# Graph network layers on 8 cores: tile groups of 4 and 4, chain buffers twice, adjacency in the order of the filter units

## The chip, the cores and the metric

One Trainium2 chip, all 8 cores, each with 16 of the 128 graphs and no traffic between cores. The metric is the device time in microseconds of the slowest core. All numbers are float32.

## The reference, cut to what matters

Four layers, each with a layer norm ahead and a residual: a continuous-filter convolution, a hyperbolic attention, a normalised graph convolution, a message passing layer. Per graph there are 64 nodes of 128 features and an adjacency of 64 x 64.

```python
# layer 0: filters from the edge lengths
h = relu(layernorm(x))
g = exp(coeff * (adj[..., None] - offsets)**2)            # 64 gaussians for each pair
Wf = (ssp(g @ W1.T + b1) @ W2.T + b2) * adj[..., None]    # ssp: softplus - ln 2
y = einsum('bjf,bijf->bif', h @ Wa.T, Wf * adj[..., None])
x = x + ssp(y @ Wd1.T + bd1) @ Wd2.T + bd2
# layer 1: attention in the Poincare ball
h = mobius_add(mobius_matvec(W, relu(layernorm(x))), bias)        # then projected
x_loc = logmap(h[:, :, None], h[:, None, :])                      # for each pair
att = sigmoid(silu([x_self, x_loc] @ w1.T + b1) @ w2.T + b2)      # for each pair
s = sum_j(att * x_loc * adj)
t = silu([x_self, s] @ mlp_w1.T + mlp_b1) @ mlp_w2.T + mlp_b2 + x_self
x = x + expmap0(silu(logmap0(expmap(t, h))))
# layer 2
h = relu(layernorm(x)); x = x + (d_norm * adj * d_norm.T) @ h @ W + b
# layer 3
h = relu(layernorm(x))
m = (adj.T @ (h @ Ws)) / max(deg, 1) + h @ Wr
x = x + [h, m] @ W_upd
```

## The kernel before

**Tiles and stages.** Two graphs fill the 128 partitions and make a tile; a core has 8 tiles. The first stage works on pairs: each tile has 4096 pair columns per graph, cut into 8 filter units of 512 columns. A unit is eight matmuls that make the filters' inner layer (`filters`, L771, token F), a softplus on ScalarE (`softplus`, E), two batches of eight matmuls for the second layer (`messages`, M), two products with node features on VectorE (`product`, P), and for every two units a batch of selector matmuls that sums over j (`sums`, S). ScalarE makes the gaussians of a tile in two passes, squares (token S on ScalarE) and exp (G), in halves of a tile; tile 0 in three pieces, the first two of 1024 columns. The adjacency comes from DRAM with every row broadcast to 64 partitions; a piece takes its columns from both halves of a row, and the units alternate between the halves (`part` in `filters`).

**Groups and chains.** After the sums over j of a tile everything is a function of the node. It is done for a group of tiles at a time, in four chains of dependent steps that run over TensorE, ScalarE, VectorE, GpSimd and DMA. The groups have 4, 3 and 1 tiles (`SIZES`). The chains are named by letter and group (a0, b0, c0, d0, a1 and so on):

- a, `lead`: end of layer 0, layer norm, mobius product, up to `h`. 73 VectorE steps, most on one number for each node and tile (`b_small`, 128 x 4 numbers), some on 128 numbers a tile.
- b, `pair`: per pair of nodes the coefficients `U` and `VP`, and two wide projections of `h` per two tiles (`r0`, `r1`) that are written to DRAM (`hw`) by SyncE (L534). Then SyncE writes U (L538), places v in `BY_I` (eight issues, L544) and U in `BY_J` (four, L552).
- attention of a group: SyncE loads the node rows of a tile from `hw` (`load_rows`, token R, 16 issues a tile, L516 and L519); GpSimd multiplies `BY_I` with `BY_J` (`outer`, O, two a batch, L675); TensorE makes a quarter tile of pairs (`inputs`, I, 32 matmuls, L836); ScalarE applies silu in two halves (`silu`, T, L1095); TensorE takes the dot product with the attention vector (`dots`, D, L855). An input batch waits for the silu of the batch two halves back, as PSUM holds six banks of them. At a group's end ScalarE takes tanh of the dots (`weights`, Z, L1104), SyncE sends them through DRAM to `f_pat` (L560, L566).
- c, `mix`: weighted sums over neighbours, two-layer network, back out of the ball, to the new x. 76 VectorE steps, the first (L1606) waits for `f_pat`. The last makes x (L1724).
- d, `last`: layers 2 and 3. 27 VectorE steps; the last matmuls go per two tiles as well (`p0`, `p1`). Then SyncE stores the group's x.

All chains share one PSUM bank (`FILL_BANK`), so a matmul of any chain waits until the one before it has been read out.

**The order.** Each engine runs one list of turns written out in `ORDER`, by tokens: one turn is one step of a stream, `M*2` two of them. An engine takes its turns strictly in this order, and a turn that waits holds all that follow. The token K on TensorE is a filler, one matmul of 512 columns on constants whose result nobody reads (`keep_busy`, L867); it is recorded as two matmuls.

**Buffers of the chains.** `bXC`, `bSQ`, `bHT`, `bMX` (128 numbers a tile) and `BS` are shared by lead and pair of all groups, so group g's centring waits for the `hw` writes of the group before: `before(V, d_hw, g * 64)`.

Of the kernel before, what the change touches and what calls it, by code (L numbers as in the profile page):

```python
# [36 lines left out]
GROUPS = len(SIZES)  # L37
FIRST = tuple(sum(SIZES[:g]) for g in range(GROUPS))
GT = max(SIZES)
COLS = GT * P  # L40
# [61 lines left out]
    "act": (  # L102
# [6 lines left out]
    "dve": (  # L109
# [108 lines left out]
def write_program(nc, ctx, t, out):  # L218
# [27 lines left out]
    adj_pairs = t["adj"].rearrange("b i j -> b (i j)")  # L246
# [16 lines left out]
    for pack, names in enumerate(PACK_COLS):  # L263
        for k, name in enumerate(names):
# [20 lines left out]
            for buf in (G[2][:, 0:PAIRS // 2], G[2][:, PAIRS // 2:PAIRS], PRS[:, 0:PAIRS // 2])]  # L285
# [10 lines left out]
    bXC, bSQ, bHT, bMX = (sb("b_" + n, [P, GT, P]) for n in ("xc", "sq", "ht", "mx"))  # L296
    by, ba, bden, bn, bq, bm, bT, boy, bz = (sb("b_p" + n, [P, GT, NODES]) for n in
                                            ("y", "a", "den", "n", "q", "m", "t", "oy", "z"))
# [9 lines left out]
    BS = sb("b_small", [P, len(B_ROWS), GT])  # L308
# [57 lines left out]
    def of_group(g, *bufs):  # L366
        return [buf[:, 0:SIZES[g]] for buf in bufs]
# [102 lines left out]
    def sp_program():  # L470
# [4 lines left out]
        def load_first_adj(at):  # L475
            part = slice(at, at + 1) if at < 2 else slice(2, 4)
            for graph in range(2):
                src = adj_pairs[graph:graph + 1, :].rearrange("b (h q x) -> b h q x", h=2, x=BANK)[:, :, part]
                to = G[0][halves[graph], :].rearrange("p (h q x) -> p h q x", h=2, x=BANK)[:, :, part]
                shape = [NG, 2, part.stop - part.start, BANK]  # L480
                if at < 2:
                    SP.dma_start(to.rearrange("p h q x -> p h (q x)"), src.rearrange("b h q x -> b h (q x)")
                                 .broadcast_to([NG, 2, BANK])).then_inc(s_adj_first[at], 16)
                else:
                    SP.dma_start(to.rearrange("p h q x -> p h (q x)"), src.rearrange("b h q x -> b h (q x)")
                                 .broadcast_to([NG, 2, 2 * BANK])).then_inc(s_adj[0], 16)
# [38 lines left out]
        def pair(g):  # L525
# [6 lines left out]
            for u, buf in enumerate((bXC, bSQ)):  # L532
                for n in range(2):
                    SP.dma_start(d["hw_t"][u][n][:, nodes, :], buf[:, 0:size]).then_inc(d_hw, 16)  # L534
# [75 lines left out]
    def gp_program():  # L610
# [73 lines left out]
        def lead(g):  # L684
            (sq,), sB = of_group(g, bSQ), sB_of(g)
            yield
            GP.wait_ge(i_hb, 3)
            if g == 0:
                GP.wait_ge(d_later, 16 * len(later_weights))
            GP.wait_ge(b["c1"], g + 1)  # L690
            GP.tensor_tensor(sq, row(rows["hb"], g), of_nodes(sB("c2")), ALU.mult).then_inc(b["hc"], 1)
            GP.wait_ge(b["hc"], g + 1)
            yield

        def pair(g):
            num, sB = numbers("pair", g), sB_of(g)
            pden, py, pm, poy, pT, vt = of_group(g, bden, by, bm, boy, bT, VT)
# [70 lines left out]
    def pe_program():  # L768
        reached, met = [0], [0]

        def filters(n):  # L771

            tile, s = n // PARTS, n % PARTS
            part = s // 2 + s % 2 * (PARTS // 2)
            if n in (0, 2, 4):
                PE.wait_ge(s_gauss, 1 + n // 2)
            if tile and s < 2:
                PE.wait_ge(s_gauss, 2 * tile + s + 2)
            before(PE, s_ssp, n - 1)
# [1164 lines left out]
```

## Time and profile before

| | us |
|---|---|
| runs | 516.24, 477.98, 481.07 (median 481.07) |
| profiled execution | 480.94 |
| its span (slowest core, first to last instruction) | 479.1 |
| spans of the eight cores | 468.8 to 479.1, median of each die 473.0 and 472.0 |
| busy in the span: TensorE, VectorE, ScalarE, GpSimd | 394.7, 273.3, 309.9, 89.3 |

The profile is one execution on the slowest core; times are from the start of its span. Matmuls overlap and their ends are modelled, so a busy TensorE is not one at its peak. The clock that TensorE was granted is given as a share of 2.4 GHz: 1.00 is the full clock, 0.50 is 1.2 GHz. The time that counts lies 1.8 us above the span.

### The profile page before, as it was taken

How to read it: one execution, taken by the hardware profiler on the slowest of the kernel's cores; microseconds unless marked ns; L12 is line 12 of the kernel's file. 1: busy time of each engine (PE TensorE's matmuls, PEld its weight loads, DVE VectorE, ACT ScalarE, POOL GpSimd, SP SyncE). 2: the span in 40 equal slices, each digit the busy share in tenths (PEclk: the TensorE clock that was granted, in tenths of full speed). 3: DMA queues.
4: the chain of work that ended last, by engine and by line, in shares of the span. 5: the costliest groups of instructions: out<-in, count | busy, mean ns of one | idle time of the engine just before them, and what ended most of it. 6: DMA issues, size and time to landing. Idle time of an engine off the chain costs nothing.

```text
span 479.1 us, 11153 instructions; the slowest of 8 cores (468.8 to 479.1 us)
## 1 busy us (share of the span) xinstructions
PE 394.7 (82%) x4350; PEld 262.1 (55%) x4350; DVE 273.3 (57%) x940; ACT 309.9 (65%) x406; POOL 89.3 (19%) x145
## 2 busy tenths in 40 slices
PE   6598999999999999999999778865779505956635
PEld 2265677766768586777767744433345204624322
DVE  5046543533425446787794679574735843387773
ACT  1778689749857898864454588785937931662331
POOL 4014010010000000012002409503623123421110
PEclk9588999999999999999999999998879955879967
DMA  7980976208071080002002656352640342000000
GB/s 95 242 204 24 218 170 137 41 1 176 1 155 25 1 176 1 3 1 82 9 14 61 120 94 86 84 90 56 100 81 1 72 74 49 3 24 24 1 16 7
DMA packets 31316, 33.82 MB, mean 71 GB/s; under 512 B 10144, under 2 KB 28192, under 8 KB 30368
## 3 DMA queue, kind: packets, MB, share of 16 engines
q1 hardware_dynamic: 31264, 33.11, 34.8%
q8 instruction: 35, 0.57, 0.5%
q14 instruction: 17, 0.14, 0.1%
HBM read 29.17 MB, written 3.67 MB: 69 GB/s over the span
## 4 chain that ended last, share of the span: by engine, by line
PE 62%; DVE 12%; ACT 8%; DMA 7%; SPq 5%; issue 5%; POOL 1%; DVEq 0%; ACTq 0%; POOLq 0%
PE PS L794 26%; PE PS L782 13%; PE PS L817 6%; PE PS L836 4%; ACT f_h L1095 3%; DMA f_gauss<-in_adj 3%; PE PS L879 2%; PE PS L855 2%; DMA f_prod<-hw_d 2%; DMA att_d<-a_att 2%; DVE f_small L1302 2%; DVE f_small L1306 2%; SPq L516 1%; SPq L519 1%; ACT L1064 1%
## 5 line engine op out<-in xcount | busy, mean ns | idle before, releaser
L794 PEld LDWEIGHTS PS<-w_pack,f_h 128*128 128x128 f32 x1024 | 122.2, 193 | 43.5 <-issue 32.0
L1791 DVE TENSOR_TENSOR f_prod<-PS,f_rf 128x512 f32<-128x512 f32 x128 | 87.8, 689 | 91.6 <-PE PS L794 85.0
L794 PE MATMUL PS<-w_pack,f_h 128*128 128x128 f32 x1024 | 136.7, 284 | 2.2 <-ACT f_h L1086 1.6
L1086 ACT ACTIVATE f_h<-PS,w_pack 128x1024 f32<-128x1024 f32 x64 | 70.4, 1112 | 39.9 <-PE PS L782 36.7
L1095 ACT ACTIVATE f_h<-PS,w_pack 128x1024 f32<-128x1024 f32 x64 | 68.3, 1112 | 26.9 <-PE PS L836 25.3
L782 PE MATMUL PS<-f_gauss,w_pack 64*64 64x512 f32 x512 | 70.9, 640 | 6.6 <-ACT f_gauss L1080 6.6
L1064 ACT ACT_TABLE_LOAD x46 | 59.0, 1283 | 1.5 <-PEq L1936 0.7
L675 POOL TENSOR_TENSOR f_gauss<-a_by_i,a_by_j 128x256 f32<-128x256 f32 x64 | 39.4, 642 | 47.9 <-DMA a_by_j<-u_d 29.3
L836 PE MATMUL PS<-f_gauss 32*128 32x128 f32 x768 | 31.5, 306 | 19.2 <-ACT f_h L1095 8.6
L836 PEld LDWEIGHTS PS<-f_gauss 32*128 32x128 f32 x768 | 27.1, 208 | 33.1 <-issue 22.0
L855 PE MATMUL PS<-f_h,w2sel 128*32 128x512 f32 x256 | 34.9, 626 | 5.1 <-ACT f_h L1095 4.9
L1074 ACT ACTIVATE f_gauss<-f_gauss,c_off 128x2048 f32<-128x2048 f32 (+1 forms) x17 | 32.1, 1895 | 7.3 <-DMA f_gauss<-in_adj 7.3
L817 PE MATMUL PS<-f_prod,f_sel 128*32 128x128 f32 x1024 | 34.0, 275 | 0.0
L649 POOL COPY f_sel<-f_at 64x64 f32<-64x64 f32 x16 | 4.8, 301 | 150.8 <-PE PS L817 150.2
L1080 ACT ACTIVATE f_gauss<-f_gauss 128x2048 f32<-128x2048 f32 (+1 forms) x17 | 30.4, 1807 | 0.2
L817 PEld LDWEIGHTS PS<-f_prod,f_sel 128*32 128x32 f32 x1024 | 26.8, 110 | 3.3 <-issue 0.8
L867 PE MATMUL PS<-less 128*128 128x512 f32 x46 | 26.5, 702 | 2.3 <-ACT f_h L1095 1.3
L782 PEld LDWEIGHTS PS<-f_gauss,w_pack 64*64 64x64 f32 x512 | 14.8, 136 | 20.8 <-issue 15.3
L1111 ACT ACTIVATE f_gauss<-PS 128x512 f32<-128x512 f32 (+2 forms) x15 | 6.8, 452 | 22.9 <-PE PS L873 15.0
L1302 DVE TENSOR_TENSOR b_small<-b_small 128x3 f32<-128x3 f32 (+7 forms) x93 | 19.1, 206 | 2.8
L1306 DVE SCALAR_TENSOR_TENSOR b_small<-b_small 128x3 f32<-128x3 f32 (+4 forms) x72 | 14.9, 207 | 2.5
L867 PEld LDWEIGHTS PS<-less 128*128 128x128 f32 x46 | 9.7, 230 | 9.2 <-issue 6.3
(246 smaller groups left out, 424.8 us busy)
## 6 DMA issues: line engine op xcount, KB each, us to landing
f_gauss<-in_adj SPq DMA_DIRECT2D x14, 1024.0 KB, 12.2
f_gauss<-hw_d SPq DMA_DIRECT2D x96, 64.0 KB
f_prod<-hw_d SPq DMA_DIRECT2D x32, 64.0 KB
f_gauss<-in_adj SPq DMA_DIRECT2D x4, 256.0 KB, 11.0
f_gauss<-in_adj SPq DMA_DIRECT2D x2, 512.0 KB, 9.8
att_d<-a_att SPq DMA_DIRECT2D x3, 256.0 KB, 2.4
x<-in_x_lanes SPq DMA_DIRECT2D x2, 256.0 KB, 3.9
f_at<-in_adjT_rows SPq DMA_DIRECT2D x2, 256.0 KB, 17.6
```

Of the source, the lines that this page charges most:

```text
L675: GP.tensor_tensor(OUTER[s % OUTER_BUFS][:, j], by_i.unsqueeze(3).broadcast_to(shape), BY_J[:, 2 * k:2 * k + 2, tile, j, :].unsqueeze(2).b ...
L782: last = PE.matmul(pre(n)[half, graph, :], W1two[halves[graph], half], G[tile % G_BUFS][halves[graph], part * BANK:(part + 1) * BANK], sta ...
L794: last = PE.matmul(post(m)[:, b_of * P:(b_of + 1) * P], H[n % H_BUFS][:, graph, b_of * P:(b_of + 1) * P], W["W2T"][:], start=True, stop=True)
L817: last = PE.matmul(to[rows_of(c)], SEL[tile % SEL_BUFS][:, graph, 4 * batch + 16 * half + b_of, :], PR[m % PR_BUFS][:, b_of, :], start=Fal ...
L836: last = PE.matmul(PS[:, (4 * s + c) % IN_BANKS, (2 * j + u) * P:(2 * j + u + 1) * P], ROWS[n][rows_of(c), 2 * k + u, j, :], OUTER[s % OUT ...
L855: last = PE.matmul(PS[part:part + 32, Z_BANK, :].rearrange("p (b x) -> p b x", b=2), w2sel[:, 32 - lane:64 - lane], SI[(2 * s + h) % SI_BU ...
L867: PE.matmul(PS[:, 4 * reached[0] % IN_BANKS, :], less[:], less[:].unsqueeze(1).broadcast_to([P, 4, P]), start=True, stop=True)
L1064: A.preload_act_table_set(name)
L1074: A.activation(pairs, pairs, ACT.Square, bias=cols["off"][:]).then_inc(s_diff, 1)
L1086: A.activation(H[n % H_BUFS][:], pre(n), ACT.Softplus, bias=cols["b1"][:]).then_inc(s_ssp, 1)
L1095: A.activation(SI[p % SI_BUFS], PS[:, first:first + 2, :].rearrange("p b n -> p (b n)"), ACT.Silu, bias=cols["att_b1"][:]).then_inc(s_silu, 1)
L1791: V.tensor_tensor(PR[m % PR_BUFS], post(m).rearrange("p (b f) -> p b f", b=4), rf, MU).then_inc(s_prod, 1)
```

## The change

Groups of 4 and 4 tiles. The four wide buffers and the small numbers of the chains exist twice (`LEADS`, `BS`), for even and odd groups, and the centring waits for the `hw` writes of the group two back. On the host the adjacency is laid out in the order of the filter units, so that a unit reads the columns of its own number, the halves of a tile are contiguous, and so are the first pieces; the second wait for gaussians moves from unit 1 to unit 4 of a tile. `ORDER` is new on all five engines; there are 90 fillers in place of 16. The wide pair buffers are still shared by both groups (`PAIRED`).

```diff
-SIZES = (4, 3, 1)
+SIZES = (4, 4)
+HELD = [max(SIZES[0::2]), max(SIZES[1::2])]
...
-    bXC, bSQ, bHT, bMX = (sb("b_" + n, [P, GT, P]) for n in ("xc", "sq", "ht", "mx"))
+    LEADS = [[sb(f"b_{n}{k}", [P, size, P]) for n in ("xc", "sq", "ht", "mx")] for k, size in enumerate(HELD)]
-    BS = sb("b_small", [P, len(B_ROWS), GT])
+    BS = [sb(f"b_small{k}", [P, len(B_ROWS), size]) for k, size in enumerate(HELD)]
...
+    FIRST_PIECES = (slice(0, 2 * BANK), slice(2 * BANK, 4 * BANK), slice(4 * BANK, PAIRS))
     def piece(tile, at):
-        pairs = G[tile % G_BUFS][:].rearrange("p (h q x) -> p h q x", h=2, x=BANK)
+        pairs = G[tile % G_BUFS]
         if tile:
-            return pairs[:, at]
-        return pairs[:, :, at] if at < 2 else pairs[:, :, 2:]
+            return pairs[:, at * PAIRS // 2:(at + 1) * PAIRS // 2]
+        return pairs[:, FIRST_PIECES[at]]
...
         def filters(n):
-            part = s // 2 + s % 2 * (PARTS // 2)
-            if tile and s < 2:
-                PE.wait_ge(s_gauss, 2 * tile + s + 2)
+            if tile and s in (0, PARTS // 2):
+                PE.wait_ge(s_gauss, 2 * tile + (s > 0) + 2)
...
-            before(V, d_hw, g * 64)
+            before(V, d_hw, (g - 1) * 64)
...
+    in_units = arrays["adj"].reshape(ALL_GRAPHS, 2, PARTS // 2, BANK).transpose(0, 2, 1, 3)
```

Of the new order, the parts that matter most. SyncE, after its loads (before, then after):

```diff
-b0*4 R*4 b1 R b1*3 c0 R*2 b2 R c1 b2*3 M c2 d0 d1 d2
+b0 R*2 b0*3 R*2 c0 b1 R b1*3 R M R*2 c1 d0 d1
```

The start on TensorE, ScalarE (I is a step of the input features there, whose first two are the squares of the two halves) and VectorE (X is a step of the features):

```diff
-pe  F X M F X*2 M F M X M*2 F*2 X F M X
+pe  X F M*2 X*2 F X F M*2 F*2 X F M F M X*2
-act I S G S G I E I E S E G I E*2 S
+act I S G I S G E I S E G E*2 I E*3
-dve X*4 P*3 X*2 P*2
+dve X*5 P*2 X P*3
```

The end of TensorE's list, from the last filter unit on, in the new kernel (I, D and M in turn, with the steps of the chains between):

```diff
+F M*2 S M c0 M*2 S M*3 I M S*2 I D a1 I a1 D I a1 K D I a1 D I a1 D I
+a1 D I K*2 D I D I D I D K I D K I D I D b1 I D b1 I b1 D*2 b1 K*2 b1 K*36 I*2 D I D I c0 D I D I c0 D I
+D I D c0 I c0 I D*2 K I D I D I D I K D K I D I D*2 K c1 K*10 c1 K c1*3 K*2 d0*2 K*6 d0 K d0*4 K*8 d1 K d1
+K*6 d1 K d1*2 K d1 K d1*5
```

In the other lists of the new kernel: GpSimd `b0*3 c0 O*6 Z O*7 a1 Z O*3 b1*3 Z O c0 O*7 b1 O*5 c0`; ScalarE `E*3 T c0 T Y T*2 a1 T a1 T*3 a1 T a1 T*2 a1*2 T*5 a1 T a1 T*11 b1 T*2 b1*2 T*2 b1 Z b1*3 T*7 c0 T*4 c0`; VectorE `b1*24 c0 b1*23 c0 b1 c0 b1*2 c0*18 b1 c0*55 d0*2 c1 d0`, so that the first three steps of c0 stand inside b1.

## Rows read from the trace of the kernel before

**Rows 1.** Table by stage: stretch, length, busy PE, PEld, DVE, ACT, POOL, clock, DMA, GB/s.
```profile
0.00:49.90 49.90, 38.35 (x236) 22.45 (x237) 22.22 (x56) 33.19 (x29) 12.34 (x22) 0.79 0.72 146
49.90:278.70 228.80, 225.21 (x2665) 164.64 (x2664) 127.28 (x309) 161.82 (x171) 18.36 (x32) 1.00 0.34 72
278.70:330.10 51.40, 40.25 (x629) 21.40 (x629) 34.65 (x105) 43.73 (x56) 19.07 (x30) 1.00 0.52 84
330.10:427.30 97.20, 60.34 (x723) 35.65 (x723) 55.40 (x291) 56.94 (x105) 32.46 (x50) 0.77 0.28 51
427.30:479.10 51.80, 30.50 (x106) 17.98 (x106) 33.80 (x182) 14.23 (x49) 7.08 (x11) 0.83 0.05 17
```

**Rows 2.** One line's instructions: duration in ns (min/median/max), first and last start.
```profile
L1104 ACT ACTIVATE a_att<-PS,c_att_b x6: 466/470/475, 329.2 to 426.8; 128x256 f32<-128x256 f32 x6
```

**Rows 3.** Timeline: start, duration, instruction; last copy of sums, mix chain's first step.
```profile
278.38 0.28 ACT L1274 ACTIVATE f_y<-PS 128x128 f32<-128x128 f32 x1
...
336.25 0.50 DVE L1606 SCALAR_TENSOR_TENSOR f_pam<-f_pat,f_pam 128x128 f32<-128x128 f32 x2 [2.83 <-DMA f_pat<-att_d]
```

**Rows 4.** Timeline of the start: first piece on ScalarE, second half's transposes on TensorE.
```profile
13.15 1.15 ACT L1074 ACTIVATE f_gauss<-f_gauss,c_off 128x1024 f32<-128x1024 f32 x1 [5.58 <-DMA f_gauss<-in_adj]
...
38.38 1.07 PE L1024 MATMUL PS<-ident,f_gauss 128*128 128x128 f32 x4 [2.39 <-DVE f_gauss L1306]
```

**Rows 5.** TensorE groups from 247 to 266 us: first and last of a1's seven.
```profile
L879 PE MATMUL PS<-w_pack,b_ht 128*128 128x128 f32 x6 | 0.9, 292 | 0.0
...
L873 PE MATMUL PS<-ident,f_y 128*128 128x128 f32 x3 | 0.5, 273 | 0.0
```

**Rows 6.** Timeline: the first inputs on TensorE; two of SyncE's row loads.
```profile
272.19 1.17 PE L836 MATMUL PS<-f_gauss 32*128 32x128 f32 x32 [1.80 <-issue]
...
312.99 0.93 SPq L519 DMA_DIRECT2D f_gauss<-hw_d  x2
```

**Rows 7.** Timeline of b1: second wide matmul, U, first outer product after it.
```profile
305.71 0.70 PE L895 MATMUL PS<-w_pack,b_ht 128*128 128x256 f32 x2
...
319.98 0.64 DVE L1306 SCALAR_TENSOR_TENSOR n_u<-b_pm,b_pn 128x192 f32<-128x192 f32 x1
...
331.03 0.64 POOL L675 TENSOR_TENSOR f_gauss<-a_by_i,a_by_j 128x256 f32<-128x256 f32 x1 [10.63 <-DMA a_by_j<-u_d]
```

**Rows 8.** Timeline: two and three fillers in a row at full clock.
```profile
432.11 1.88 PE L867 MATMUL PS<-less 128*128 128x512 f32 x4
...
447.69 2.74 PE L867 MATMUL PS<-less 128*128 128x512 f32 x6
```

**Rows 9.** One line's instructions: the fillers, two records each, over the whole span.
```profile
L867 PE MATMUL PS<-less x46: 592/593/1222, 1.0 to 474.9; 128*128 128x512 f32 x46
```

**Rows 10.** Timeline of TensorE: two undisturbed input batches in a row.
```profile
373.34 1.17 PE L836 MATMUL PS<-f_gauss 32*128 32x128 f32 x32 [0.26 <-ACT f_h L1095]
...
375.83 1.17 PE L836 MATMUL PS<-f_gauss 32*128 32x128 f32 x32 [0.32 <-ACT f_h L1095]
```

**Rows 11.** One line's instructions from 363 to 366 us: squares of four tiles.
```profile
L1116 ACT ACTIVATE f_gauss<-f_gauss x4: 292/294/310, 364.0 to 364.9; 128x128 f32<-128x128 f32 x4
```

**Rows 12.** Timeline: the same steps on four tiles and on one.
```profile
383.45 0.69 DVE L1302 TENSOR_TENSOR h<-h,f_small 128x512 f32<-128x512 f32 x1
...
459.08 0.29 DVE L1302 TENSOR_TENSOR h<-h,f_small 128x128 f32<-128x128 f32 x1
...
438.34 1.13 PE L879 MATMUL PS<-f_gauss,f_sel 128*128 128x128 f32 x8 [2.42 <-DVE x L1779]
...
476.35 0.46 PE L879 MATMUL PS<-f_gauss,f_sel 128*128 128x128 f32 x2 [0.54 <-DVE x L1779]
```

**Rows 13.** Timeline of VectorE: first step of c2, its x, last step of d2.
```profile
436.23 0.93 DVE L1606 SCALAR_TENSOR_TENSOR f_pam<-f_pat,f_pam 128x32 f32<-128x32 f32 x2
...
464.05 0.35 DVE L1724 SCALAR_TENSOR_TENSOR x<-h,f_small,x 128x128 f32<-128x128 f32 x1
...
476.85 0.35 DVE L1779 SCALAR_TENSOR_TENSOR x<-PS,g_small,x 128x128 f32<-128x128 f32 x1 [0.64 <-PE PS L879]
```

More of the change, by code:

```diff
@@ L295, in write_program @@
     X, H1 = sb("x", [P, TILES, P]), sb("h", [P, TILES, P])
-    bXC, bSQ, bHT, bMX = (sb("b_" + n, [P, GT, P]) for n in ("xc", "sq", "ht", "mx"))
-    by, ba, bden, bn, bq, bm, bT, boy, bz = (sb("b_p" + n, [P, GT, NODES]) for n in
-                                            ("y", "a", "den", "n", "q", "m", "t", "oy", "z"))
+    LEADS = [[sb(f"b_{n}{k}", [P, size, P]) for n in ("xc", "sq", "ht", "mx")] for k, size in enumerate(HELD)]
+    PAIRED = [sb("b_p" + n, [P, GT, NODES]) for n in ("y", "a", "den", "n", "q", "m", "t", "oy", "z")]
+    bSQ = LEADS[0][1]
     def node_rows(buf, first=0):
@@ L357, in sB_of @@
     def sB_of(g):
-        return rows_at(BS, B_ROWS, slice(0, SIZES[g]))
+        return rows_at(BS[g % 2], B_ROWS, slice(0, SIZES[g]))
     def sF_of(g):
@@ L364, in sG, with lead_bufs, pair_bufs @@
         return rows_at(GS, G_ROWS, tiles_of(g))
-    def of_group(g, *bufs):
-        return [buf[:, 0:SIZES[g]] for buf in bufs]
+    def lead_bufs(g):
+        return [buf[:, 0:SIZES[g]] for buf in LEADS[g % 2]]
+    def pair_bufs(g):
+        return [buf[:, 0:SIZES[g]] for buf in PAIRED]
     def at_tiles(g, *bufs):
@@ L475, in load_first_adj @@
         def load_first_adj(at):
-            part = slice(at, at + 1) if at < 2 else slice(2, 4)
+            part = FIRST_PIECES[at]
             for graph in range(2):
[L478 to L486, printed above, removed]
+                SP.dma_start(G[0][halves[graph], part], adj_pairs[graph:graph + 1, part].broadcast_to(
+                    [NG, part.stop - part.start])).then_inc(s_adj_first[at] if at < 2 else s_adj[0], 16)
         def load_adj(tile):
@@ L531, in pair @@
             SP.wait_ge(b["rc"], quads_upto(g))
-            for u, buf in enumerate((bXC, bSQ)):
+            for u, buf in enumerate(lead_bufs(g)[0:2]):
                 for n in range(2):
-                    SP.dma_start(d["hw_t"][u][n][:, nodes, :], buf[:, 0:size]).then_inc(d_hw, 16)
+                    SP.dma_start(d["hw_t"][u][n][:, nodes, :], buf).then_inc(d_hw, 16)
             yield
@@ L684, in lead @@
         def lead(g):
-            (sq,), sB = of_group(g, bSQ), sB_of(g)
+            _, sq, _, _ = lead_bufs(g)
+            sB = sB_of(g)
             yield
@@ L696, in pair @@
             num, sB = numbers("pair", g), sB_of(g)
-            pden, py, pm, poy, pT, vt = of_group(g, bden, by, bm, boy, bT, VT)
+            py, _, pden, _, _, pm, pT, poy, _ = pair_bufs(g)
+            vt = VT[:, 0:SIZES[g]]
             yield
@@ L782, in filters @@
                     last = PE.matmul(pre(n)[half, graph, :], W1two[halves[graph], half],
-                                     G[tile % G_BUFS][halves[graph], part * BANK:(part + 1) * BANK],
+                                     G[tile % G_BUFS][halves[graph], s * BANK:(s + 1) * BANK],
                                      start=True, stop=True)
@@ L906, in lead @@
                 PE.wait_ge(i_w3, 2)
+            xc, _, ht, _ = lead_bufs(g)
             PE.wait_ge(s_yev, FIRST[g] + size)
@@ L917, in lead @@
             PE.wait_ge(b["xc"], g + 1)
-            turn(num["t"], g, bXC)
+            turn(num["t"], g, xc)
             yield
             taken(PE, num["t"])
-            per_tile(num["m"], g, lambda k: bHT[:, k, :], lambda k: W["WT"][:])
+            per_tile(num["m"], g, lambda k: ht[:, k, :], lambda k: W["WT"][:])
             yield
@@ L926, in lead @@
             for k in range(size):
-                last = PE.matmul(line(num["d"])[:, k:k + 1], bHT[:, k, :], whb[:], start=True, stop=True)
+                last = PE.matmul(line(num["d"])[:, k:k + 1], ht[:, k, :], whb[:], start=True, stop=True)
             last.then_inc(s_fill, 1)
@@ L932, in pair @@
             num, size = numbers("pair", g), SIZES[g]
+            _, _, ht, mx = lead_bufs(g)
             yield
@@ L940, in pair @@
                 for r in halves:
-                    last = PE.matmul(line(num["g"])[r, k * NODES:(k + 1) * NODES], bHT[:, k, r], bHT[:, k, r],
+                    last = PE.matmul(line(num["g"])[r, k * NODES:(k + 1) * NODES], ht[:, k, r], ht[:, k, r],
                                      start=True, stop=True)
@@ L948, in pair @@
                 for r in halves:
-                    last = PE.matmul(line(num["y"])[r, k * NODES:(k + 1) * NODES], ones[:, 0:NODES], bMX[:, k, r],
+                    last = PE.matmul(line(num["y"])[r, k * NODES:(k + 1) * NODES], ones[:, 0:NODES], mx[:, k, r],
                                      start=True, stop=True)
@@ L953, in pair @@
                 yield
-                two_wide(num[f"r{quad}"], bHT, WrlT[:], part)
+                two_wide(num[f"r{quad}"], ht, WrlT[:], part)
             yield
@@ L1120, in lead @@
             num, sB = numbers("lead", g), sB_of(g)
-            sq, xc, ht, mx = of_group(g, bSQ, bXC, bHT, bMX)
+            xc, sq, ht, mx = lead_bufs(g)
             width = SIZES[g] * P
@@ L1158, in pair @@
             num, sB = numbers("pair", g), sB_of(g)
-            mx, ht, pa, py, poy, pm = of_group(g, bMX, bHT, ba, by, boy, bm)
+            xc, _, ht, mx = lead_bufs(g)
+            py, pa, _, _, _, pm, _, poy, _ = pair_bufs(g)
             yield
@@ L1174, in pair @@
                 filled(A, n)
-                A.activation(bXC[:, part, :], quads(n)[:, 0:part.stop - part.start, 0:P], ACT.Copy).then_inc(b["rc"], 1)
+                A.activation(xc[:, part, :], quads(n)[:, 0:part.stop - part.start, 0:P], ACT.Copy).then_inc(b["rc"], 1)
             yield
@@ L1358, in lead @@
             x, h_ = at_tiles(g, X, H1)
-            xc, sq, mx = of_group(g, bXC, bSQ, bMX)
+            xc, sq, _, mx = lead_bufs(g)
             ts, tt, stt, recip, rsum, series, blend, rsqrt = ops(own_l)
@@ L1486, in pair @@
             num, sB = numbers("pair", g), sB_of(g)
-            pn, pq, pa, py, pden, pz, pT, pm = of_group(g, bn, bq, ba, by, bden, bz, bT, bm)
+            _, sq, _, _ = lead_bufs(g)
+            py, pa, pden, pn, pq, pm, pT, _, pz = pair_bufs(g)
             sF = sF_of(g)
@@ L1529, in pair @@
                 V.wait_ge(b["rc"], quads_upto(g - 1) + quad + 1)
-                V.tensor_tensor(bSQ[:, part, :], quads(n)[:, 0:some, P:2 * P],
+                V.tensor_tensor(sq[:, part, :], quads(n)[:, 0:some, P:2 * P],
                                 cs_all[:, FIRST[g] + part.start:FIRST[g] + part.stop].unsqueeze(2).broadcast_to([P, some, P]),
```

3 lines of the change are left out of this document (2 added, 1 removed), and 49 rows, old and new, of the table ORDER.

## The prediction

> **What bounds the kernel now.** I read the page first: TensorE is busy 82% of the span and carries 62% of the chain that ended last, which would suggest that TensorE is the limit everywhere. The table by stage corrects this [rows 1]. I cut the span at the first sums over j, the last copy of such sums, the end of the first group's attention weights, the end of the last group's, and the end; the cuts are the rows of the first copy and of the six tanh pieces [rows 2, 3]. Up to 278.7 us TensorE is full (225.2 of 228.8 at clock 1.00): filters, messages and sums bound that stage, and whatever else TensorE does there lengthens it. From 278.7 to 330.1 ScalarE is busy 43.7 of 51.4: the silu of the first four tiles, with other chains between. From 330.1 to 427.3 no engine is full (TensorE 60, VectorE 55, ScalarE 57 of 97.2), and the clock is 0.77: this is chain latency, the one-tile group's chains and DMA round trips included. From 427.3 on only chains of dependent small operations run (VectorE 33.8 of 51.8).
>
> So the groups matter in three ways. Chain work on TensorE before 278.7 costs time. After it, what counts is how often a chain's latency lies bare. At the end, the last group's mix and last chains lie bare, and their length grows with that group's tiles: one before, four after. The new order spends in the last stage what it saves in the third.
>
> **The change part by part.** The profiled execution took 480.9 us (median of three runs 481.07), with a span of 479.1, so 1.8 lie around the span. I sum against 479.1.
>
> *Start.* Two terms. The first adjacency pieces become contiguous runs of 1024 numbers; the same bytes move. ScalarE waited 5.58 us for the first piece [rows 4], so the gain is 0 to 5.6; I take 0, since the bytes and the queue's order up to there are the same. The Trainium skill (DMA: Bandwidth & Descriptors, section Specifications) puts the size from which a transfer runs at line rate at 512 B; both layouts are above it, so by that rule this edit is worth nothing, while the row allows up to 5.6. No row of before shows the longer runs under that load, so the trace does not decide yet. Second, on this core TensorE stood 2.39 us for the second half of the features [rows 4], and the clock of the stage was 0.79 [rows 1]. ScalarE now squares that half ahead of the second piece, and VectorE reaches its rsqrt one product sooner. I take -2.5 (range -6 to 0, since the slowest of eight cores may again be one with a bad start).
>
> *Filter stage.* Group 1's lead chain leaves it, as it now has to wait for tile 7's sums. Its TensorE work there is seven groups, 0.9 to 0.5 us each, 5.0 together [rows 5]. One input batch fewer stands ahead of the last sums (1.2), and the first turn of the mix chain comes in (0.7). The stall of 1.80 us ahead of the first inputs [rows 6] goes, as the node rows of tiles 0 and 1 are now sent before group 0's U and v. That puts 32 issues on SyncE's queue, 0.93 us for two [rows 6], 14.9 in all, ahead of the two, eight and four that the outer products need; they lie beside the 28 VectorE steps from the second eviction to U, some of them behind products, and only what outlasts these delays. On GpSimd the first product of group 0's mix chain, which waits for the last filter unit, now stands ahead of all outer products; some eight message batches of 1 us on TensorE cover it. As the first inputs come soon after group 0's U, I book a new wait of 0.9, between 0 and 4. Sum: -5.0 - 1.2 + 0.7 - 1.8 + 0.9 = -6.4.
>
> *Double chain buffers, small-number rows, gauss waits at s = 4 in place of 1.* Nothing: TensorE and ScalarE are already fed in 49.9 to 278.7 [rows 1], and with two groups the second one starts some 20 us after the first one's node rows are written, so the wait that is dropped (for those writes) was already past. If that cover were gone, the centring in group 1's lead chain would wait for the rest of the writes. The filters read the same 512 columns as before, and the new gauss wait only comes later in a tile.
>
> *First attention stage, 51.4 us.* ScalarE's list from the last sums to the first weights had 29 silus and six table loads; it will have 30 silus and four loads, with a four-tile lead chain in place of parts of three other chains. By durations 47.3 us against 47.2. I take +0.3, range -4 (half of the idle 7.7 us goes) to +3.
>
> *Between the attention of the two groups.* This is where a stall moves to. Group 1's pair chain ends after the first weights, with nothing else to do for TensorE but 36 fillers. From the first weights: the first of two wide matmuls, its two evictions and the second matmul end at 3.0. Before, the second's start plus 0.70 to the end of U took 14.2 us for three tiles [rows 7]; four tiles add 2.6 (some 21 wide VectorE operations by 0.07, two reciprocals by 0.45). Three steps of group 0's mix chain now stand in VectorE's queue inside it, the first waiting for the attention weights' round trip: before, 6.2 us from the weights to that step [rows 2, 3], which just fits; 1.7 for the three. So U is at 21.5. U to the outer products took 10.4 [rows 7]; SyncE's eight and four issues are the same, the pieces larger: 11.2, and 1.2 for the two products: TensorE's inputs of tile 4 start 33.9 us after the first weights. The 36 fillers cost 0.86 each (three took 2.74, two 1.88) [rows 8], so they end at 3.0 + 31.0 = 34.0: a tie. Range 32 to 40: if the round trip is late, all behind that step on VectorE is late with it, up to the outer products and rows.
>
> *Second attention stage.* Inputs must wait for the silu two back and the silu for the inputs: undisturbed a batch takes 2.49 us [rows 10]; 16 take 39.8. Group 0's mix chain puts 8.1 us of ScalarE work between (three copies, a wide silu, eight squares in two sets of 1.3 us [rows 11], three small ones and two table loads of 1.28), and last silu, last dots and the weights add 3.1: 51.0 (range 45 to 54). The third stage, 97.2 before, becomes 33.9 + 51.0 = 84.9: -12.3.
>
> *End.* Before: 8.9 us from the weights to the mix chain's first step, 28.2 to its x, 12.8 for the last chain, 1.9 to the end [rows 1, 13]. For four tiles: 6.2 as above, as no other chain holds VectorE. A 512-wide VectorE step takes 0.69 against 0.29, four-tile matmuls 1.13 against 0.46, squares 0.3 a tile and 0.19 more where sums are read [rows 11, 12]: along the mix chain 3.0 us a tile (VectorE 1.1, TensorE 0.8, ScalarE 1.0 of it), 9.1 for three; the GpSimd step grows too. One-tile c2 held about 2.0 us of the other group's last steps, the new one holds 1.1: 28.2 + 9.1 - 2.0 + 1.1, with GpSimd's growth 37.0. Last chain: 3.3 a tile, 9.9, and a second pair of projections, 2.6, less 0.8 for two matmuls that ran at the low clock: 24.5. Store 2.4. Sum 70.1 against 51.8: +18.3 (range 14 to 24).
>
> Total: 479.1 - 2.5 - 6.4 + 0.3 - 12.3 + 18.3 = 476.5, with 1.8 around it 478.3: **478 us**.
>
> **Rivals.** *Faster, 466 us:* the stages run at their busiest engine's work. The second attention stage is then 44.5 (32 silus by 1.11, 8.1 and 0.8), the first loses 4 of its idle, the end 2: 478.3 - 6.5 - 4 - 2. For it: many waits of the third stage, low clock included, come from the one-tile group. Against: the batch cycle of 2.49 [rows 10] is already latency, not work.
>
> *Slower, 492 us or more:* the fillers stand in TensorE's queue ahead of tile 4's inputs, in a fixed number. At the lower clock a filler record takes up to 1.22 in place of 0.59 us [rows 9], so each filler, at 1.2 in place of 2.4 GHz, costs some 0.86 more. The run of 36 is a tie with the data, so every slow filler is delay: 15 of them put the time 2% over the median, 16 give 478 + 13.8, all 36 509. For it: the clock was 0.77 in the third stage. Against: TensorE is fed up to there, at clock 1.00 in the first attention stage [rows 1]. By the Trainium skill (TensorE: Matmul & The Clock Gate, Part 1) the throttled state is the default and activity releases it, so the fillers would free the clock themselves and only the first ones be slow, for perhaps 480; no run here shows it yet.
>
> *No change, 484 us:* the round trip of the weights is late as it was for the second group, and group 1's U, queued behind that step, comes 5.6 us late.
>
> **How the numbers follow.** My forecast has 0.40, with an own range of 471.5 to 485; late round trip 0.14; faster rival 0.30; slow fillers 0.16. A measurement of this kernel can tell some 2% from no change, 471.4 to 490.7: faster 0.30, same 0.54, slower 0.16. Leaving out the ends of both outer cases, the range is 463 to 491.
>
> **What would show it.** The last copy of sums should come near 270 us, the first weights end near 321, tile 4's inputs start near 355, the last weights end near 406, and some 70 us follow. Right if TensorE's row of fillers reaches up to tile 4's inputs at clock 1.00. Wrong if the fillers last well over 31 us, if silus of the second group follow each other faster than 2.4 us a batch, or if the end is much shorter than 65 us, because the chain's steps overlap more than I added up.

## The result: 0.7% slower, and where it went

The changed kernel takes 482.57 us (median of 20 runs) against 481.01 (20 runs): ratio 1.0066, interval 1.0045 to 1.0088. Forecast were 478 us, 463 to 491, and "no change" as the likeliest class. The time lies in the range, but the sign of the small difference is wrong: -0.6% forecast, +0.7% measured.

In some executions a pair of cores is slowed by 15 us or more, mostly in the filter stage; the comparisons leave such runs out, and the per-core medians below leave out such cores; the run without the 36 fillers had such a pair in each execution, so it has no ratio and is read on its other cores.

The table by stage of the changed kernel, slowest core (core 0, span 482.2), cut as [rows 1], with one more cut at tile 4's first inputs (columns as there):

```profile
0.00:42.20 42.20, 34.53 (x228) 20.38 (x228) 19.65 (x48) 28.43 (x26) 11.89 (x22) 0.88 0.68 146
42.20:263.20 221.00, 218.88 (x2626) 161.52 (x2628) 119.50 (x275) 164.31 (x158) 18.43 (x32) 1.00 0.37 79
263.20:315.00 51.80, 46.92 (x691) 25.32 (x684) 24.49 (x101) 44.42 (x63) 17.76 (x27) 1.00 0.31 43
315.00:348.60 33.60, 33.60 (x85) 15.04 (x83) 17.80 (x37) 4.06 (x7) 5.00 (x7) 1.00 0.51 99
348.60:409.50 60.90, 46.05 (x676) 24.65 (x676) 15.38 (x69) 42.41 (x58) 23.20 (x35) 0.94 0.48 55
409.50:482.20 72.70, 61.35 (x205) 32.27 (x203) 40.02 (x184) 19.35 (x68) 10.17 (x9) 0.93 0.04 13
```

Against [rows 1]:

| stage | before | after | moved | forecast |
|---|---|---|---|---|
| start | 49.9 | 42.2 | -7.7 | -2.5 |
| filter stage | 228.8 | 221.0 | -7.8 | -6.4 |
| first attention stage | 51.4 | 51.8 | +0.4 | +0.3 |
| third stage | 97.2 | 33.6 + 60.9 = 94.5 | -2.7 | 33.9 + 51.0, -12.3 |
| end | 51.8 | 72.7 | +20.9 | +18.3 |
| sum | 479.1 | 482.2 | +3.1 | -2.6 |

By the medians of the eight cores the third stage moved from 93.9 to 91.8, the end from 52.6 to 72.7, and start and filter stage together by -12.0.

One line is far off, the second half of the third stage: 60.9 us where 51.0 were booked, 9.9 over. The end is 2.6 over what was booked, start and filter stage are 6.6 under it. So that the time lies in the range is partly luck: misses in both directions make up for each other. What TensorE waited for there, in the list of waits from 348.6 to 409.5 (who for whom: total us, times, longest):

```profile
PE PS L831 <- DMA f_gauss<-hw_d: 5.8, 1, 5.8
PE PS L831 <- POOL f_gauss L669: 2.3, 4, 1.3
PE PS L850 <- ACT f_h L1092: 1.8, 1, 1.8
PE PS L831 <- DMA f_prod<-hw_d: 1.7, 1, 1.7
```

The two DMAs are the node rows of tiles 6 and 5. The timeline of TensorE at these inputs (L831), and around the fillers ahead of them (L862):

```profile
317.57 31.06 PE L862 MATMUL PS<-less 128*128 128x512 f32 x72
348.56 1.17 PE L831 MATMUL PS<-f_gauss 32*128 32x128 f32 x32
...
360.52 1.17 PE L831 MATMUL PS<-f_gauss,f_prod 32*128 32x128 f32 x32 [1.72 <-DMA f_prod<-hw_d]
...
371.77 1.02 PE L971 MATMUL PS<-f_gauss,w_pack 128*128 128x512 f32 x2
378.58 2.09 PE L831 MATMUL PS<-f_gauss 32*128 32x128 f32 x32 [5.79 <-DMA f_gauss<-hw_d]
380.60 2.08 PE L879 MATMUL PS<-r_mlp_b,ident 128*128 128x512 f32 x2
```

The fillers last 31.06 us (31.0 forecast) and tile 4's inputs follow at once, 33.6 after the weights. Thirty microseconds later TensorE stands 5.79 us for tile 6's rows, the granted clock falls to 0.50, and the next batch takes 2.09 in place of 1.17 us. All eight cores wait for these rows, 2.3 to 5.8 us. SyncE's queue shows why (timeline):

```profile
336.25 0.93 SPq L532 DMA_DIRECT2D u_d<-n_u  x2
337.28 5.00 SPq L538 DMA_DIRECT2D a_by_i<-n_vt  x8
342.38 1.47 SPq L546 DMA_DIRECT2D a_by_j<-u_d  x4
343.89 0.78 SPq L510 DMA_DIRECT2D f_prod<-hw_d  x2
...
350.07 1.29 SPq L578 DMA_DIRECT2D f_sel<-in_adjT_lanes  x2
351.39 4.79 SPq L580 DMA_DIRECT2D f_sel<-in_adj_lanes  x2
356.23 4.07 SPq L510 DMA_DIRECT2D f_gauss<-hw_d  x2
...
376.60 1.82 SPq L513 DMA_DIRECT2D f_gauss<-hw_d  x2
```

Behind group 1's U come tile 5's 16 row loads, then the four adjacency blocks (the second M), and only then tiles 6 and 7. The issues themselves slow down: the last two blocks take 4.79 us and the next two rows 4.07, where the first two blocks took 1.29 and two rows ahead of the blocks 0.7 to 0.8. In the kernel before, the last rows were issued at 384 us and the blocks behind them, for the last chains, at 401 (SyncE's timeline there):

```profile
384.15 0.93 SPq L519 DMA_DIRECT2D f_gauss<-hw_d  x2
...
401.58 1.27 SPq L584 DMA_DIRECT2D f_sel<-in_adjT_lanes  x2
```

The DMA view of the changed kernel from 343.9 to 378.6:

```profile
DMA packets 6522, 3.14 MB, mean 91 GB/s; under 512 B 2600, under 2 KB 6518, under 8 KB 6518
q1 hardware_dynamic: 6518, 3.08, 78.0%
```

The DMA engines are 78% busy with packets nearly all under 2 KB. The chain of waits runs through it: the last of tile 6's rows land 11.36 us after they were issued, behind 2.57 and 2.10 us of issuing:

```profile
357.25 2.57 SPq L510
364.66 2.10 SPq L510
367.17 11.36 DMA f_gauss<-hw_d
378.58 2.09 PE PS L831 x32
```

### The profile page after: what moved, and what is told of

It is laid out like the page before. It is cut to its first block, busy times and chain, and to the rows that moved or that the text cites. A ratio compares the mean times of both kernels' runs of the same rounds, so it can differ in the third digit from the quotient of the medians.

```text
span 482.2 us, 11137 instructions; the slowest of 8 cores (475.2 to 482.2 us)
## 1 busy us (share of the span) xinstructions
PE 441.3 (92%) x4488; PEld 279.2 (58%) x4488; DVE 236.8 (49%) x711; ACT 303.0 (63%) x377; POOL 86.5 (18%) x131
## 4 chain that ended last, share of the span: by engine, by line
PE 63%; DVE 12%; ACT 7%; DMA 6%; issue 4%; SPq 4%; POOL 3%; DVEq 0%; POOLq 0%; ACTq 0%
PE PS L789 26%; PE PS L777 12%; PE PS L812 7%; PE PS L831 5%; ACT f_h L1092 3%; PE PS L862 3%; PE PS L850 3%; DMA f_gauss<-hw_d 2%; DMA f_gauss<-in_adj 2%; POOL f_gauss L669 2%; PE PS L874 2%; SPq L510 1%; ACT f_gauss L1222 1%; ACT f_gauss L1113 1%; PE PS L1035 1%
## 5 line engine op out<-in xcount | busy, mean ns | idle before, releaser
L789 PEld LDWEIGHTS PS<-w_pack,f_h 128*128 128x128 f32 x1024 | 120.8, 192 | 42.4 <-issue 31.1
L789 PE MATMUL PS<-w_pack,f_h 128*128 128x128 f32 x1024 | 134.2, 282 | 2.4 <-ACT f_h L1083 2.2
L862 PE MATMUL PS<-less 128*128 128x512 f32 x194 | 91.4, 616 | 5.7 <-ACT f_h L1092 4.7
L1083 ACT ACTIVATE f_h<-PS,w_pack 128x1024 f32<-128x1024 f32 x64 | 69.9, 1112 | 33.4 <-PE PS L777 30.0
L777 PE MATMUL PS<-f_gauss,w_pack 64*64 64x512 f32 x512 | 68.3, 624 | 3.6 <-DMA w_pack<-in_pack 3.6
L862 PEld LDWEIGHTS PS<-less 128*128 128x128 f32 x194 | 36.7, 198 | 48.4 <-issue 39.2
L831 PEld LDWEIGHTS PS<-f_gauss 32*128 32x128 f32 x768 | 24.7, 192 | 24.7 <-POOL f_gauss L669 9.9
L831 PE MATMUL PS<-f_gauss 32*128 32x128 f32 x768 | 29.1, 289 | 9.4 <-DMA f_gauss<-hw_d 5.8
L850 PE MATMUL PS<-f_h,w2sel 128*32 128x512 f32 x256 | 33.9, 604 | 2.0 <-ACT f_h L1092 2.0
L1626 DVE TENSOR_TENSOR f_gauss<-PS,f_gauss 128x512 f32<-128x512 f32 x2 | 1.4, 692 | 40.8 <-PE PS L883 40.8
L1108 ACT ACTIVATE f_gauss<-PS 128x512 f32<-128x512 f32 x10 | 5.9, 593 | 18.7 <-PE PS L868 11.7
L831 PEld LDWEIGHTS PS<-f_gauss,f_prod 32*128 32x128 f32 x256 | 8.0, 186 | 9.9 <-POOL f_gauss L669 4.5
```

The costliest lines, as they stand in the source:

```text
L789: last = PE.matmul(post(m)[:, b_of * P:(b_of + 1) * P], H[n % H_BUFS][:, graph, b_of * P:(b_of + 1) * P], W["W2T"][:], start=True, stop=True)
L831: last = PE.matmul(PS[:, (4 * s + c) % IN_BANKS, (2 * j + u) * P:(2 * j + u + 1) * P], ROWS[n][rows_of(c), 2 * k + u, j, :], OUTER[s % OUT ...
L850: last = PE.matmul(PS[part:part + 32, Z_BANK, :].rearrange("p (b x) -> p b x", b=2), w2sel[:, 32 - lane:64 - lane], SI[(2 * s + h) % SI_BU ...
L862: PE.matmul(PS[:, 4 * reached[0] % IN_BANKS, :], less[:], less[:].unsqueeze(1).broadcast_to([P, 4, P]), start=True, stop=True)
L1083: A.activation(H[n % H_BUFS][:], pre(n), ACT.Softplus, bias=cols["b1"][:]).then_inc(s_ssp, 1)
```

## Experiments

Stages are medians of a profiled execution's eight cores unless a core is named; "cores" is the median span of the cores over all runs, with that of the kernel before on the same chip; a ratio is the time against that of the kernel before on the same chip, with a 95% interval.

**Blocks behind the rows.** The last chains alone read the blocks.

```diff
-b1 R b1*3 R M R*2 c1
+b1 R b1*3 R*3 M c1
```

> The changed kernel with one word of SyncE's order moved: the adjacency blocks (4 issues, 512 KB in small packets), which only the last chains read, go behind the row loads of tiles 6 and 7 instead of between those of tiles 5 and 6. Theory: they keep tile 6's rows back; TensorE waited 5.79 us for them and 1.72 us for tile 5's, and ran the next batches at the low clock. Then both waits go, the stretch from tile 4's first inputs to the last weights falls from 61 us to 51 to 53 us, and the time from 482.6 to 473 to 475 us. Rival: the stretch is held by ScalarE, which has group 0's mix chain between its silus, and the wait for rows only hides that; then the waits go but the stretch stays at 58 to 61 us and the time at 480 to 482.6 us.

Measured: third stage 88.0 against 91.8, cores 472.9 (before 473.2), ratio 0.9964 (0.9906 to 1.0023). Tile 6's rows come in time on every core, so the blocks ahead of them in the queue were what kept them. But only core 4 reached 51.3 us, the others take 52.6 to 56.3; on these seven a new gap stands two batches later, in the middle of a batch (core 2; the bracket gives idle time, "issue" means that no releaser shows):

```profile
381.27 1.17 PE L831 MATMUL PS<-f_gauss 32*128 32x128 f32 x30
384.20 0.48 PE L831 MATMUL PS<-f_gauss 32*128 32x128 f32 x2 [1.76 <-issue]
```

**Blocks sent 50 us sooner.**

```diff
-sp  R*2 c0 b1 R b1*3 R M R*2        gp  Z O*7 a1 Z O*3 b1*3 Z O c0
+sp  R*2 M c0 b1 R b1*3 R*3          gp  Z O*3 Z O*4 a1 Z O*3 b1*3 O c0
```

> The changed kernel with the adjacency blocks (4 issues, 512 KB) sent some 50 us sooner: behind the row loads of tile 3, ahead of the wait for the first weights, when the queue is empty (GpSimd clears their buffers earlier for that). Theory: the waits for the rows of tiles 5 and 6 go, and so do the 0.8 to 2.4 us in which seven of eight cores' TensorE stood without a releaser at tile 6's third inputs when the blocks came behind tile 7's rows; tile 4's first inputs to the last weights takes 51.3 us as on the one core without such a gap; first weights to last weights 85 us, cores' median 470 us. Rival: those gaps have nothing to do with the blocks; then they stay and the stretch is 88 us, the cores' median 473 us.

Measured: the waits for tile 6 are gone, but the gap moved forward and grew. Core 0:

```profile
357.62 0.45 PE L831 MATMUL PS<-f_gauss,f_prod 32*128 32x128 f32 x2 [0.33 <-ACT f_h L1092]
362.60 2.09 PE L831 MATMUL PS<-f_gauss,f_prod 32*128 32x128 f32 x30 [4.52 <-issue]
```

It is 0.8 to 4.7 us on the eight cores. On the four with over 4 us the rest of the batch then runs at the low clock (2.09 us), on the others at the full one. The third stage is 91.6, cores 473.5 (before 474.1), ratio 0.9901 (0.9858 to 0.9945). The profiled execution took 483.2 us and the median of this kernel's runs is 478.4, so the gaps may be larger here than in most runs. Half of the theory fell: without the blocks at this place the gaps stay.

**Tile 7's rows held back**, on top of the run above:

```diff
+            if tile == 7:
+                SP.wait_ge(s_pair, 22)
```

> The kernel with the adjacency blocks sent sooner, and tile 7's row loads held back until the inputs of tile 5's second batch are done (some 6 us later). There TensorE stood 0.8 to 4.7 us in the middle of a batch of inputs, with no releaser, while the queue held the rows of tiles 6 and 7. Theory: it waits for its own instructions, which come over the same DMA engines behind the row packets; with fewer rows in the queue the gap falls under 1.5 us on all cores, first weights to last weights from 91.6 to 85 to 87 us, the cores' median from 473 to 468 us. Rival: the gap has nothing to do with the depth of the queue and stays.

Measured: no such gap on any core. Core 0, from the first weights to tile 4's inputs and on to the last weights:

```profile
313.90:347.50 33.60, 33.60 (x81) 15.03 (x80) 17.45 (x37) 4.10 (x7) 4.11 (x7) 1.00 0.51 99
347.50:398.80 51.30, 44.03 (x675) 23.36 (x675) 15.37 (x69) 42.26 (x58) 23.17 (x35) 1.00 0.38 55
```

Clock 1.00 throughout, and 33.6 + 51.3 against the 33.9 + 51.0 of the forecast; the median of the eight cores is 84.9 for the whole third stage. So the gaps go with the rows that stand in the queue. Times on that chip were less clear: cores 472.4 (before 473.0), ratio 1.0014 (0.9969 to 1.0058). So it was run again beside the changed kernel on one chip:

> The changed kernel itself again, beside the next one on the same chip, since the runs so far stood on different chips. First weights to last weights some 92 us, with the waits for the rows of tiles 5 and 6; the cores' median some 3 us above that of the kernel before.

> The changed kernel with the blocks sent sooner and the rows of tile 7 later, as before, now beside the changed kernel on one chip. Theory: the crowded queue costs the changed kernel 4 to 7 us, so this one's cores' median is that much lower and its time 477 us or less. Rival: the stretch is shorter only in single profiled executions, and over many runs the two are within 2 us.

Measured: the changed kernel 1.0053 (1.0008 to 1.0098), this one 0.9881 (0.9838 to 0.9923); cores 476.9 and 470.9 (before 474.9). In this profiled execution of the changed kernel the crowding took the second form: gaps of 1.2 to 2.6 us without a releaser on all eight cores, and waits for rows of at most 1.5. The third stage is 89.5 and 85.4 in the two profiled executions, 4.1 of the 6.0 us. Rows or gap, the crowded queue behind U costs the change some 6 us on this chip. How much it varies by chip stays open.

**Without the run of 36 fillers.**

```diff
-D*2 b1 K*2 b1 K*36 I*2
+D*2 b1 K*2 b1 I*2
```

> The changed kernel without the run of 36 fillers between group 1's second wide matmul and tile 4's inputs; the other fillers stay. Forecast's step: the run is a tie with the data path (31.06 us of fillers; the outer product that tile 4's first inputs need ended 0.4 us before they started), so those inputs start at most 0.5 us earlier, and what counts is the clock: with TensorE idle some 30 us, the first inputs run at half clock, about 2.1 in place of 1.17 us a batch, for a few batches: time 482.6 to 488. Rival 1: the fillers delay: the time falls by over 1 us. Rival 2: they do nothing, the clock recovers within one batch: within 1 us of 482.6.

Core 2:

```profile
345.57 2.09 PE L831 MATMUL PS<-f_gauss 32*128 32x128 f32 x32 [30.67 <-issue]
348.98 2.09 PE L831 MATMUL PS<-f_gauss 32*128 32x128 f32 x32 [1.32 <-POOL f_gauss L669]
351.00 1.61 PE L850 MATMUL PS<-f_h,w2sel 128*32 128x512 f32 x8
352.54 1.17 PE L831 MATMUL PS<-f_gauss 32*128 32x128 f32 x32
```

Tile 4's inputs start 32.9 to 33.4 us after the weights on the eight cores, 33.6 with the fillers: the run delays them by 0.7 us at most, the tie was right. Without it two batches run at the low clock and the third starts 7.0 us after the first, not 5.0. On cores 2 to 5 the third stage is 88.5 to 94.4, as with the fillers (88.8 to 94.5): the batches come later, and the waits for rows are shorter, 1.3 to 4.1 us in place of 2.3 to 7.5. So on these cores the 36 fillers win next to nothing in this kernel.

**Without the fillers at the end.** (Of the 44 K behind the last dots the first stays, the 43 others are taken out.)

> The changed kernel without the 44 fillers behind the last dots. The forecast took the end's matmuls at full clock. Theory: without fillers TensorE idles most of the end, all of its steps there run at half clock, and some 13 steps of the two chains that lie on the path grow by 0.6 to 1.0 us each: the end from the last weights on goes from 72.7 to 80 to 85 us, the time to 490 to 495 us. Rival: the clock comes back by itself or the steps lie beside other work: within 2 us of 72.7.

Measured: the end is 81.3 to 81.6 on the eight cores against 72.7, ratio 1.022 (1.0132 to 1.0307). Core 4: the table row and the mix chain's first product of the end:

```profile
408.50:489.90 81.40, 35.16 (x119) 24.70 (x117) 39.52 (x185) 19.56 (x68) 10.16 (x9) 0.57 0.04 12
420.25 2.05 PE L874 MATMUL PS<-f_gauss,h 128*128 128x128 f32 x8 [0.78 <-ACT f_gauss L1108]
```

Clock 0.57 against 0.93, and 2.05 against 1.13 us for that product: here fillers are worth 8.7 us. By the Trainium skill (TensorE: Matmul & The Clock Gate, Part 1) the throttled state is the default and activity releases it; this trace agrees, with 0.57 for the idle end and 0.93 for the one with fillers.

The last five of these fillers do not help, though. The list ends in `d1 K*5`, so they stand behind its last matmul, where nothing needs the clock any more, and the chain that ended last runs through them (changed kernel, core 0):

```profile
476.53 1.13 PE L874 MATMUL PS<-f_gauss,f_sel 128*128 128x128 f32 x8 [0.45 <-DVE x L1778]
477.50 4.46 PE L862 MATMUL PS<-less 128*128 128x512 f32 x10
```

From the last step that makes x to the end of the span it is 3.4 us on every core, and 2.3 to 2.5 in the run without them: they cost some 1.0 us.

**The layout alone, on the kernel before** (host layout, pieces, unit order and gauss wait of the change; old groups and order).

> The kernel before with one part of the change alone: adjacency in the order of the filter units (contiguous first pieces, filters read units in order, the gauss wait at the fifth unit). Forecast's step: worth nothing, 481 us (first sums stay at 43 to 46 us on most cores). Rival: the longer contiguous runs bring the first pieces in faster; ScalarE's wait of 5.58 us for the first piece shrinks, the first sums start 3 to 5 us sooner and the time is 476 to 478 us.

Measured: ratio 1.0018 (0.999 to 1.0046), as forecast for the time. The rival's marker moved, though: first sums at 42.3 in place of 45.3 us. The first piece reaches ScalarE at 9.1 to 10.5 us on the eight cores, where it was 11.6 to 13.7 on seven of the eight of the kernel before: part of the 0 to 5.6 that the prediction's row allowed was won. The filter stage is 231.4 in place of 228.2 and gives it back: TensorE is busy 1.4 us longer there and idle 1.1 longer (medians). Why is not shown.

**Chain buffers once.**

```diff
-LEADS ... for k, size in enumerate(HELD)]
+LEADS ... for k, size in enumerate(HELD[:1])] * 2
-BS = [sb(f"b_small{k}", [P, len(B_ROWS), size]) for k, size in enumerate(HELD)]
+BS = [sb("b_small0", [P, len(B_ROWS), GT])] * 2
-before(V, d_hw, (g - 1) * 64)
+before(V, d_hw, g * 64)
```

> The changed kernel with the chain buffers once instead of twice, and the wait of a group's centring for the node rows of the group before put back. Forecast's step: the second set is worth nothing with two groups, as the second group's chain starts some 20 us after the first one's rows are written: 482.6 us within 1. Rival: the lead chain of group 1 runs into buffers that group 0's pair chain still reads, and the first weights come 2 us or more later: 484.5 us or more.

Measured: ratio 1.0057 (1.0021 to 1.0093) beside the change's 1.0066; first attention stage 51.8 and third stage 91.8 in both. The second set is worth nothing that these runs resolve.

**Group 0's mix chain into the gap, then no fillers among the batches.** In the 33.6 us up to tile 4's inputs ScalarE is busy for only 4.1 us and VectorE for 17.8; with the blocks sent sooner, the chain goes there, and 28 fillers stand in place of 36.

```diff
-pe  K*36 I*2 D I D I c0 D I D I c0 D I D I D c0 I c0 I D*2 K I
+pe  K*24 c0 K c0 K c0 K c0 K I*2 D I D I D I D I D I D I D I D I D K I
-act b1*3 T*7 c0 T*4 c0 T*4 c0 T*3 c0 T*4 c0    gp  b1*3 Z O c0 O*7
+act b1*3 c0*4 T*4 c0 T*8 c0 T*6 c0             gp  b1*3 c0 O*2 c0 O*6
```

> The blocks sent sooner as in the run beside it, and the transposes, matmuls, copies and first squares of group 0's mix chain moved from between the second group's silus into the stretch before tile 4's inputs, where only fillers ran (GpSimd's product for it ahead of the outer product; 28 fillers instead of 36). Theory: the stretch before tile 4's inputs has 10 us in which the other engines idle, and the chain's steps up to the squares take 9 to 11 us, so tile 4's inputs still start some 33.5 us after the first weights, and from there to the last weights it takes 46 to 47 us in place of 51.3: 5 us less than the kernel with the blocks alone. Rival: the chain ends later than the data for tile 4, and what is won behind is lost ahead: less than 2 us.

Measured: third stage 86.3 against 91.6, cores 470.8 against 473.5 (before 474.1), ratio 0.9897 (0.9826 to 0.9969) against 0.9901 with the blocks alone. So the gain shows in the cores, and in the time of the slowest one it is not clear of the noise. In two places the starts of two batches are 3.5 and 5.5 us apart in place of 2.5. There fillers stand among the batches; core 7:

```profile
384.76 1.17 PE L831 MATMUL PS<-f_gauss 32*128 32x128 f32 x32 [0.32 <-ACT f_h L1092]
387.16 1.12 PE L862 MATMUL PS<-less 128*128 128x512 f32 x2 [1.23 <-ACT f_h L1092]
...
389.21 1.13 PE L862 MATMUL PS<-less 128*128 128x512 f32 x2
390.27 1.17 PE L831 MATMUL PS<-f_gauss 32*128 32x128 f32 x32
```

In this kernel a filler waits for the silu of the batch ahead of it and holds what follows. The next run leaves these three fillers out and moves nothing else; the text written ahead of it calls this a steady order, with the dots as the reason, but the dots' place among the inputs is the same in both:

```diff
-pe  D I D I D I D K I D I D I D I K D K I D I D*2 K c1
+pe  D I D I D I D I D I D I D I D I D I D*2 K c1
```

> The kernel with group 0's mix chain moved ahead of tile 4's inputs, and TensorE's order in the second group's attention made steady: each batch of inputs ahead of the dots of the batch before, where the order had twice let the dots go first (a gap of 3.5 and one of 5.5 us between two batches in place of 2.5), with the three fillers there left out. Theory: those gaps were places for the mix chain's ScalarE work, which now lies elsewhere, so 4 us are won: first weights to last weights 82 us in place of 86.3, cores' median 467 us. Rival: ScalarE's chain work is what fills them still; less than 1 us.

> The steady order and the later rows of tile 7 together, on top of the earlier mix chain and blocks. If both gains are real and apart, first weights to last weights 80 to 82 us, the cores' median 466 us, the time 471 to 473 us against 480 before. If the gaps for instructions only move to the next fetch, as they did when the blocks moved, no better than the steady order alone.

Measured: third stage 82.5 and 80.8; cores 467.3 and 467.2 (before 473.0); medians 472.18 and 473.48 us against 479.61, ratios 0.9918 (0.9879 to 0.9957) and 0.9933 (0.9881 to 0.9985). The batches at the two places now start 2.5 us apart. Both kernels are faster than the one before on their chip, where the changed kernel was slower on its two; side by side with it they were not run. With the chain moved, holding tile 7's rows adds nothing to the time. Core 4 of the first, the fastest of its eight in this stage:

```profile
313.80:347.00 33.20, 32.12 (x92) 15.09 (x91) 19.91 (x40) 7.07 (x17) 4.35 (x8) 1.00 0.52 99
347.00:394.10 47.10, 37.22 (x642) 20.03 (x643) 23.05 (x82) 39.41 (x51) 23.50 (x35) 0.96 0.42 61
```

ScalarE's work went up from 4.10 us (core 0 of the run with tile 7's rows held) to 7.07 in a stretch that got no longer. The next stretch has a median over the eight cores of 49.3 us, and of 47.6 with tile 7's rows held, against 51.4 for the rows held without the chain moved.

## Why the prediction was right or wrong, point by point

**The step that failed** is the second attention stage, "51.0 (range 45 to 54)", with its premise one paragraph earlier: "SyncE's eight and four issues are the same". The prediction followed the queue up to the outer products and put at nothing what follows. Behind them stood 48 row issues and four of the blocks for the stage just costed, 3.6 MB by the page's sizes (48 times 64 KB, 4 times 128 KB); the order quoted ahead of the prediction has this M between the R. The kernel before has the blocks behind all rows. The stage took 60.9; with the queue thinned 51.3. The missing term was some 10 us on the slowest core of the profiled execution and 6 over many runs on one chip, where it is the difference between -1.2% and +0.5%. So the forecast's sum for this stage holds for a queue in which the rows come in time, and that was the premise that failed.

**Right:** the tie (U 21.2 us after the weights, 21.5 forecast; fillers 31.06 against 31.0; inputs at 33.6 against 33.9). The late round trip did not come: weights to first step 6.4 against 6.2. First attention stage +0.4 against +0.3. Filter stage -7.8 against -6.4. Double buffers and layout make no difference to the time, each shown alone.

**Mis-sized:** the start. -7.7 against -2.5 on the slowest cores (medians of the cores 45.3 and 40.7). The term "I take 0" for the layout was off: alone it moves that marker by 3.0, though the same bytes move, and the filter stage gives them back. By the Trainium skill (DMA: Bandwidth & Descriptors, section Specifications) both layouts lie above the size for line rate; the earlier first piece does not bear out that they are alike here, and the measurement decides. So start and filter stage have to be read together, -15.5 against -8.9, or -12.0 by the medians. What of the rest is the new start order was not tried alone. The end: 72.7 against 70.1. By terms: weights to the mix chain 6.4 (6.2), mix chain 37.9 (37.0), last chain 25.0 (24.5), last x to the end 3.4 (2.4). The first three are each a little short. The fourth was right for the store, 2.3 to 2.5 without the fillers behind it, and left out the five fillers at the end of the list, 1.0. The 2.6 that a fourth tile adds to U is 2.4 by the terms given for it, which changes nothing in the tie. Timeline rows of these cuts:

```profile
415.90 0.48 DVE L1605 SCALAR_TENSOR_TENSOR f_pam<-f_pat,f_pam 128x128 f32<-128x128 f32 x2
...
453.73 0.08 DVE L1723 DVE_READ_ACCUMULATOR x<-h,f_small,x 128x1 f32 x1
...
477.70 1.13 DVE L1778 SCALAR_TENSOR_TENSOR x<-PS,g_small,x 128x128 f32<-128x128 f32 x4 [1.31 <-PE PS L874]
```

**The rivals.** Slow fillers: did not come, all 36 ran at 0.86 us. The fast rival's claim for the second attention stage, 44.5, is not how this order runs (51.3 with the rows in time). With the chain moved ahead and no fillers among the batches it came to medians of 49.3 and 47.6. Batches still start some 2.5 us apart, as in the forecast, so what was won is chain work and fillers between them, not the cycle itself.

## What to carry to other kernels

When a stage's inputs come by DMA, cost its queue to the last transfer that the stage reads, not only to the first: bytes behind each other over the rate that the trace shows, against the time at which each is read. Put a transfer that nobody waits for where the queue is empty, and keep the queue thin while a long engine program runs. A gap in a chain was worth more here as room for another chain than as a place for fillers: from the run with tile 7's rows held to the last one, on one chip, the cores fell from 472.4 to 467.2, three fillers among the batches included. Where there is no other chain, fillers pay, 8.7 us at the end of this kernel. Among batches, or behind the last matmul, they cost.

## What was not expected of the hardware

TensorE can stop in the middle of a batch with nothing to wait for: for 0.8 to 4.7 us, after 2 of 32 matmuls in two runs and after 30 in another, and not at all when tile 7's rows were held back. That it waits for its own instructions is inferred, from two things. One is the place. With all its recorded instructions counted from the start (weight loads, matmuls and waits), TensorE stops ahead of number 7869 on all eight cores of the run with the blocks sooner and of the second profile of the changed kernel, ahead of 8125 a second time on three cores of the former, and ahead of 8381 on seven cores with the blocks behind the rows: 256 apart each time. The other is the time. In the DMA view of the gap on core 0 (357.6 to 362.6 us) one instruction packet stands among the rows:

```profile
q1 hardware_dynamic: 646, 0.41, 62.9%
q8 instruction: 1, 0.02, 2.1%
```

It has 16,384 bytes and ended at 360.8 us; the batch went on at 362.6. In all 26 gaps of the three runs TensorE went on 1.3 to 1.9 us after such a packet had ended. With the rows held back the packets had ended 5.2 to 5.7 us before TensorE came to 7869 and 8125, and it did not stop. No run moved the instructions themselves.

The Trainium skill (Runtime: NRT & Kernel Launch, Instruction fetch mechanics) says that engines fetch their program in 16 KiB blocks of 256 instructions over a DMA queue, and that crossing from one block to the next is mostly hidden. The packet's size and the distance of 256 agree; that it is hidden does not hold here while rows crowd the queue.
